# Reordered head, first ratios and low matmuls in a convolutional NNMF kernel

**Profile.** The page is one execution under the profiler, slowest core; times in us unless marked ns, Lnnn a source line. Parts: engine busy times, 40 slices in busy tenths (PEclk is TensorE's granted clock), DMA queues, the critical chain, the costliest instruction groups (busy, mean ns, idle before and its releaser), DMA issues.

```text
span 895.3 us, 17293 instructions; the slowest of 8 cores (891.6 to 895.3 us)
## 1 busy us (share of the span) xinstructions
PE 868.5 (97%) x6642; PEld 429.7 (48%) x6642; DVE 681.2 (76%) x1321; ACT 562.1 (63%) x1061; POOL 493.4 (55%) x521
## 2 busy tenths in 40 slices
PE   9899999999999999999999999999999999999898
PEld 5434544544554454454454454445445545544544
DVE  5977877977877787797787778778779778877731
ACT  2756756856766675685685576567568557656352
POOL 4346655755665665575565566567557556646000
PEclk9999999999999999999999999999999999999999
DMA  4032212211311221231131122122123112212133
GB/s 118 17 99 67 58 40 54 70 36 44 74 49 40 60 58 40 52 73 34 42 75 39 41 69 49 43 59 59 43 48 75 39 40 71 51 41 57 40 109 86
DMA packets 57299, 50.53 MB, mean 56 GB/s; under 512 B 15776, under 2 KB 56832, under 8 KB 57088
## 3 DMA queue, kind: packets, MB, share of 16 engines
q1 hardware_dynamic: 50992, 47.06, 21.2%
q10 hardware_dynamic: 6224, 2.36, 1.2%
HBM read 5.43 MB, written 2.81 MB: 9 GB/s over the span
## 4 chain that ended last, share of the span: by engine, by line
PE 72%; DVE 10%; DMA 6%; ACT 4%; POOL 4%; issue 2%; SPq 1%; DVEq 0%; POOLq 0%
PE ps L509 35%; PE ps L468 27%; DMA h_odd<-h_even 4%; PE ps L454 3%; PE ps L518 2%; DVE h L990 2%; PE ps L552 2%; DVE h L973 2%; POOL h_even L414 2%; DVE ps L987 1%; POOL usum L409 1%; DVE ps L986 1%; POOL xseed L398 1%; PE ps L639 1%; PE ps L624 1%
## 5 line engine op out<-in xcount | busy, mean ns | idle before, releaser
L509 PE MATMUL ps<-r_even,wt_c 128*64 128x392 f32 x1200 | 407.0, 494 | 4.8 <-ACT r_odd L728 3.9
L509 PE MATMUL ps<-r_odd,wt_c 128*64 128x392 f32 x1200 | 407.2, 494 | 0.0
L468 PE MATMUL ps<-h_odd,wt_t 128*64 128x392 f16 (+1 forms) x1728 | 322.8, 344 | 8.6 <-DMA h_odd<-h_even 8.5
L468 PE MATMUL ps<-h_even,wt_t 128*64 128x392 f16 (+1 forms) x1728 | 322.8, 344 | 0.0
L509 PEld LDWEIGHTS ps<-r_even,wt_c 128*64 128x64 f32 x1200 | 161.3, 136 | 201.4 <-issue 181.0
L398 POOL TENSOR_TENSOR xseed<-xn,seed 128x448 f32<-128x448 f32 (+1 forms) x200 | 214.1, 1086 | 76.1 <-ACT seed L718 63.4
L468 PEld LDWEIGHTS ps<-h_odd,wt_t 128*64 128x64 f16 x1728 | 185.2, 109 | 134.8 <-DMA h_odd<-h_even 22.4
L414 POOL TENSOR_TENSOR h_even<-h,h_even 128x392 f16<-128x392 f32 x192 | 167.6, 889 | 61.6 <-ACT h_even L738 61.1
L468 PEld LDWEIGHTS ps<-h_even,wt_t 128*64 128x64 f16 x1728 | 185.2, 109 | 5.9
L973 DVE SCALAR_TENSOR_TENSOR h<-ps,h 128x392 f32<-128x392 f32 x192 | 105.8, 561 | 107.3 <-PE ps L509 107.1
L509 PEld LDWEIGHTS ps<-r_odd,wt_c 128*64 128x64 f32 x1200 | 161.3, 136 | 25.5 <-issue 25.1
(11 more groups left out here) (84 smaller groups left out, 603.2 us busy)
## 6 DMA issues: line engine op xcount, KB each, us to landing
h_odd<-h_even SPq DMA_DIRECT2D x288, 52.5 KB, 2.0
r_odd<-r_even SPq DMA_DIRECT2D x100, 101.5 KB, 2.1
r_odd<-r_even SPq DMA_DIRECT2D x100, 87.0 KB, 2.2
h_odd<-h_even SPq DMA_DIRECT2D x48, 105.0 KB, 2.3
x_res<-in_x_phases_dram SPq DMA_DIRECT2D x1, 1568.0 KB, 8.8
y_scratch<-h SPq DMA_DIRECT2D x2, 784.0 KB, 6.8
m_n<-xn SPq DMA_DIRECT2D x32, 36.8 KB
m_y<-y_scratch SPq DMA_DIRECT2D x8, 147.0 KB
```

What stands on the lines that cost most here:

```text
L468: last = pe.matmul(dst[tile:tile + 64], wt_t[:, w_part, g, kx, :, :] .rearrange("p a b -> p (a b)"), src[:, g, h_part, a:e, col:col + W], ...
L509: last = pe.matmul(dst[tile:tile + 64], wt_c[:, g, kx, :, :].rearrange("p a b -> p (a b)"), src[:, g, a:e, kx:kx + W], start=kx == 0, stop ...
```

**Timings so far.**

| | before |
|---|---|
| time, median of 3 runs (lowest, highest) | 896.72 us (896.44, 896.87) |
| the profiled execution's own time | 897.06 us |
| span of its slowest core (all eight: 891.6 to 895.3) | 895.3 us |
| PE busy | 868.5 us, 97% |
| DVE busy | 681.2 us, 76% |
| ACT busy | 562.1 us, 63% |
| POOL busy | 493.4 us, 55% |
| mean granted PE clock of that core | 0.995 |

**Computes.**

```python
def nnmf_conv2d(x, weight, n_iterations=25, padding=1, groups=4):
    w = jnp.abs(weight);  w = w / (w.sum(axis=(1, 2, 3), keepdims=True) + EPS)
    x = x / (x.sum(axis=1, keepdims=True) + EPS)
    h0 = jnp.full((N, O, H, W), 1.0 / O)
    def body(i, h):
        recon = conv_transpose2d(h, w, padding, groups)
        ratio = x / (recon + EPS)
        h = h * conv2d(ratio, w, padding, groups)
        return h / (h.sum(axis=1, keepdims=True) + EPS)
    return lax.fori_loop(0, 25, body, h0)

x_norm = layernorm_cf(x, ln1_w, ln1_b)                 # x: (8, 96, 56, 56)
x = x + nnmf_conv2d(relu(x_norm), w_nnmf)              # 3x3, 4 groups, 25 iterations
xl = transpose(x, (0, 2, 3, 1))
h = layernorm_last(xl, ln2_w, ln2_b)
xl = xl + (gelu(h @ w1 + b1) @ w2 + b2)
return transpose(xl, (0, 3, 1, 2))
```

**Modification.** It has three parts.

- Head. ACT computes strip B's layernorm seed (`deviation_seed`) before it applies any of strip A's affine; DVE scales strip B before it clears the edge columns of the ratio buffers.
- First iteration. POOL, ACT and DVE take strip B's planes 1 and 2 earlier among strip A's.
- Loop, iterations 1 to 24. On PE the three low steps of strip A's plane 0 come after the high steps of plane 2, not before them.

```diff
@@ POOL, first iteration and loop
-                xseed_step(it, A, 1)
                 if it == 0:
                     xseed_step(it, B, 1)
+                    xseed_step(it, A, 1)
+                    xseed_step(it, B, 2)
                     xseed_step(it, A, 2)
-                    xseed_step(it, B, 2)
                     xseed_step(it, A, 3)
                 else:
+                    xseed_step(it, A, 1)
                     xseed_step(it, A, 2)
@@ PE, loop
                     transposed_high(it, A, 0)
                     transposed_high(it, A, 1)
+                    transposed_high(it, A, 2)
                     transposed_low(it, A, 0)
-                    transposed_high(it, A, 2)
                     transposed_high(it, A, 3)
@@ ACT, head
             squares(LN_X, B, r_size(B), xn_plane)
-            affine(LN_X, A, xn_plane, ACT.Relu, 0, (0, 1))
             deviation_seed(LN_X, B, r_size(B), G_LN1)
-            affine(LN_X, A, xn_plane, ACT.Relu, 0, (2, 3))
+            affine(LN_X, A, xn_plane, ACT.Relu, 0)
@@ ACT, first iteration
                     copy_ratio(it, 0)
+                    recon_seed(it, B, 2)
+                    copy_ratio(it, 1)
                     recon_seed(it, A, 2)
-                    copy_ratio(it, 1)
-                    recon_seed(it, B, 2)
                     recon_seed(it, A, 3)
@@ DVE, head
+            scale_to_unit(LN_X, 1, B, r_size(B), LN1_EPS, xn_plane)
             for col in (0, W + 1):
                 dve.memset(r_even[:, :, :, col:col + 1], 0.0)
                 last = dve.memset(r_odd[:, :, :, col:col + 1], 0.0)
             last.then_inc(r_cleared, 1)
-            scale_to_unit(LN_X, 1, B, r_size(B), LN1_EPS, xn_plane)
@@ DVE, first_ratios
                 ratio(0, B, 0)
+                normalise_x(B, 1)
+                ratio(0, A, 0)
+                newton(0, B, 1)
                 normalise_x(A, 1)
-                ratio(0, A, 0)
-                normalise_x(B, 1)
+                ratio(0, B, 1)
                 newton(0, A, 1)
+                normalise_x(B, 2)
+                ratio(0, A, 1)
+                newton(0, B, 2)
                 normalise_x(A, 2)
-                ratio(0, A, 1)
-                newton(0, B, 1)
-                normalise_x(B, 2)
-                ratio(0, B, 1)
+                ratio(0, B, 2)
                 newton(0, A, 2)
                 normalise_x(A, 3)
                 ratio(0, A, 2)
-                newton(0, B, 2)
                 normalise_x(B, 3)
-                ratio(0, B, 2)
                 newton(0, A, 3)
                 ratio(0, A, 3)
```

**Effect.** The edit saved 0.69% of the run time.

| | before | after |
|---|---|---|
| time, median (lowest, highest) of 6 runs each, same chip | 896.8 us (896.44, 897.03) | 890.68 us (888.01, 892.14) |
| ratio after / before, 95% interval | | 0.9931 (0.992 to 0.9941) |
| profiled execution's own time | 897.06 us | 889.6 us |
| span of its slowest core | 895.3 us (core 1) | 887.7 us (core 3) |
| mean of the eight cores' spans | 893.6 us | 885.0 us |

In some executions the cores of one die show a lower granted clock and the time is over 1.5% longer; those are left out of all ratios and comparisons here.

A forecast was written before the change was run, and what follows sets the result against it. The prediction took PE to bound the loop, so only its waits and clock could be won. Its terms summed as 896.7 - 6 (loop) - 1.3 (first iteration) - 0.4 (head) = 889.0 us, range 886.3 to 892.5.

The forecast's parts named there:

- Loop: Loop, strip A: plane 2's high steps cover the DMA waits, about 7 us gone, 1 us back elsewhere, net -6 us.
- The way to the other side: Loop: plane 0's reconstruction up to 1.07 us later, ACT late, PE pays 0.3 us more than won per iteration; about 899 us.
- First iteration: First iteration: earlier seed, Newton and ratio let strip B's plane 2 copy end some 2 us sooner; net -1.3 us.
- the hand-over: First iteration: plane 2's copy ends sooner, next convolution then waits for plane 3's copy, which DVE advances only about 1.5 us.
- the low clock: First iteration, after PE's 2.10 us wait: mean clock 0.60 for 4 us; about an even chance some such stretch stays.
- Head: Head: strip B's seed and scaling go earlier, its sum comes 0.4 to 0.5 us earlier; -0.4 us.

**Why the prediction was right, and where its terms were off.**

The main cause of the gain: PE is the bound of the loop and stood idle before plane 0's low steps of strip A for the DMA that shifts the low part; moving 1.07 us of ready matmuls in front of them covers that DMA. With only this move the kernel took 893.73 us against 897.6 us, ratio 0.996, and the strip A waits on a core went from 7.6 to 1.4 us. The rest is the first iteration (alone: ratio 0.9973) and a little from the head (alone: 0.9993, within its noise). The three alone multiply to 0.9926, inside the interval of the whole, 0.992 to 0.9941: the parts add up, as far as these intervals can tell.

The prediction said 889.0 us in a range of 886.3 to 892.5, by three terms. The measured time was 890.68 us. The direction and the order of the terms were right, but two sizes were off, in opposite directions (loop 6 us forecast and 3.6 measured alone, first iteration 1.3 and 2.4), and partly cancelled; that the sum came so close is in part luck.

**Loop, said to be worth 6 us (7 us of waits covered, 1 us coming back): over-sized.** Alone it gave 3.6 us on the slowest core and 4.3 us on the mean of the eight cores, from the first to the last channel sum; in the trace of the whole change that stretch shrank by 5.1 us. The waits did go: in the loop, on the mean over cores, PE's idle time in strip A behind the DMA of h's low part went from 7.9 to 1.1 us. But two things stand between a row of waits and the time. First, such a wait costs about 0.1 us less than its number. In the kernel before, an undisturbed iteration takes 31.66 us on PE, and one with a wait of 0.92 us took 32.48:

```profile
350.10 0.88 PE L525 MATMUL ps<-usum,negones 128*64 128x392 f32 x4
354.59 0.36 PE L468 MATMUL ps<-h_odd,wt_t 128*64 128x392 f16 x1 [0.92 <-DMA h_odd<-h_even]
382.58 0.88 PE L525 MATMUL ps<-usum,negones 128*64 128x392 f32 x4
```

(382.58 - 350.10 = 32.48, that is 0.82 more; with a wait of 1.19 us it was 1.09 more.) Strip A had 107 of these waits on the eight cores, 13 a core, and kept 22, so by estimate 1.1 of the 6.8 us were never there to win. Second, the later end of plane 0's reconstruction is not free: by the next point it took back 0.8 us a core in the kernel after and 1.4 us with the loop's move alone. That leaves 4.9 us, against the 5.1 measured.

**The way to the other side (plane 0's reconstruction ends up to 1.07 us later, ACT's in-order queue takes strip B's high parts late; priced at 0.3 us in each iteration more than is won, 899 us): the mechanism is real, its price was wrong.** The sum was wrong too: 24 times 0.3 is 7.2 us, and 896.7 + 7.2 - 1.3 - 0.4 is 902.2 us, not 899. And it is not a small toll on all iterations but a step. Here is the one iteration in which it struck on core 3 of the kernel after, PE, ACT, POOL and DVE in the timeline:

```profile
414.87 0.36 PE L469 MATMUL ps<-h_odd,wt_t 128*64 128x392 f16 x1 [0.15 <-DMA h_odd<-h_even]
...
415.61 0.59 ACT L712 ACTIVATE seed<-ps,guard 128x392 f32<-128x392 f32 x1 [0.17 <-PE ps L469]
...
416.69 2.56 POOL L414 TENSOR_TENSOR h_even<-h,h_even 128x392 f16<-128x392 f32 x3 [0.31 <-ACT h_even L738]
...
416.53 0.27 DVE L1000 COPY h_odd<-h_even 64x392 f16<-64x392 f16 x1
...
417.43 0.27 DVE L996 COPY h_odd<-h_even 64x392 f16<-64x392 f16 x1
417.71 0.82 DVE L1000 COPY h_odd<-h_even 64x392 f16<-64x392 f16 x1
418.57 0.81 DVE L996 COPY h_odd<-h_even 64x392 f16<-64x392 f16 x1
419.39 0.97 DVE L1000 COPY h_odd<-h_even 64x392 f16<-64x392 f16 x1
...
426.47 0.54 PE L510 MATMUL ps<-r_even,wt_c 128*64 128x392 f32 x1 [1.01 <-ACT r_odd L728]
```

and the same place one iteration earlier, 31.66 us before, where nothing happened, POOL and DVE:

```profile
383.85 2.62 POOL L414 TENSOR_TENSOR h_even<-h,h_even 128x392 f16<-128x392 f32 x3 [1.28 <-ACT h_even L738]
386.99 0.96 POOL L414 TENSOR_TENSOR h_even<-h,h_even 128x392 f16<-128x392 f32 x1 [0.53 <-ACT h_even L738]
...
384.87 0.89 DVE L1000 COPY h_odd<-h_even 64x392 f16<-64x392 f16 x1
...
386.66 0.27 DVE L1000 COPY h_odd<-h_even 64x392 f16<-64x392 f16 x1
386.96 0.27 DVE L996 COPY h_odd<-h_even 64x392 f16<-64x392 f16 x1
387.25 0.82 DVE L1000 COPY h_odd<-h_even 64x392 f16<-64x392 f16 x1
```

A DMA wait of only 0.15 us makes ACT wait 0.17 us for the reconstruction, and with that the order of two engines flips. POOL forms the low parts behind ACT's high parts. One iteration earlier it began strip B's second low part at 384.74 us, just ahead of DVE's copy (384.87), and the copy took 0.89 us. Here POOL has to wait 0.31 us and comes at 416.69 us, behind DVE's copy (416.53), which takes only 0.27 us. So DVE is 0.6 us early with the product of plane 3, ACT with its high part, and POOL has no pause of 0.53 us before its last low part: its instructions follow each other without a gap, just when DVE wants to make its shift copies. Now each copy lasts until a POOL instruction ends (0.82, 0.81 and 0.97 us here, 1.02 and 0.97 us for the next pair at 421.47, where one iteration earlier only one of the same five took more than 0.27). DVE ends the last of them 2.1 us later than in the iteration before, its ratio and ACT's copy of it come late, and PE waits 1.01 us. That iteration took 33.31 us, 1.65 more than the rest.

It happened once on four of the eight cores of the kernel after, and with the loop's move alone seven times on the eight cores. In the ten other cases the rows name no DMA wait in front, but rows name a wait only from 0.15 us on. The single instructions show that it was the same DMA all eleven times: PE's first low step of plane 0 began 4.58 to 4.75 us behind the start of the iteration's channel sum, where the undisturbed ones have 4.42. In the other 357 of iterations 1 to 23 of these two kernels it began by 4.57 us, and none of them was struck. So the kernel after stands some 0.15 us from the edge. The kernel before shows the same flip in seven iterations, with DMA waits of 1.03 to 1.20 us, but no wait for the ratio copy behind it, since PE itself had lost more than 1 us there.

With plane 0's low steps moved one place further, to behind plane 3's high steps as well, it struck in every iteration: 33.36 us in place of 31.66, 927.5 us in all. So this path costs 1.5 to 1.7 us in an iteration that it strikes and nothing in the others. Against the kernel before, that kernel's loop took 33 us more, 1.4 us an iteration more than it won, not 0.3: a delay of 1.07 us is nearly free, one of 2.1 us is ruinous.

The Trainium skill, page "SBUF — State Buffer", section "Who interferes with whom", says that VectorE copies in a two-port mode and GpSimd instructions take a shared pair of ports for a whole instruction, and the one that comes second is blocked until the first ends. The trace agrees: the copies end at 418.53, 419.38 and 420.36 us, each within 0.15 us behind the end of a POOL instruction. That these copies run in such a mode is inferred from this and not seen in a run.

**First iteration, said to be worth 1.3 us: under-sized; it gave 2.4 us alone.** The prediction saw the hand-over (plane 2's copy sooner, then a wait for plane 3's copy). It let DVE advance plane 3's copy by only about 1.5 us; counted from the first convolution, ACT began it at 10.50 us in place of 12.49 on the mean of the eight cores, 2.0 us sooner. It also read the waits on a core whose slow clock hid the one for plane 3, and gave the low clock an even chance to stay. These are the waits of PE in the kernel before on core 0, whose clock did not fall:

```profile
49.53 0.54 PE L509 MATMUL ps<-r_even,wt_c 128*64 128x392 f32 x1 [2.10 <-ACT r_odd L728]
52.76 0.54 PE L509 MATMUL ps<-r_even,wt_c 128*64 128x392 f32 x1 [1.02 <-ACT r_odd L728]
```

So 2.10 + 1.02 = 3.12 us of waiting at full clock became 0.62 + 0.51 = 1.13, a gain of 2.0 us by the order alone: first convolution to first channel sum went from 17.2 to 15.2 us. On the five cores where the clock fell it had taken 17.64 to 17.85 us, and the other 0.45 to 0.65 us is the clock. In this stretch the clock stayed at full speed on all eight cores in each of the three kernels with the new order. DVE lost its 1.03 us idle, as said, because ACT makes the seed of strip B's plane 2 earlier.

**Head, said to be worth 0.4 us: somewhat under-sized in the trace, not resolved in the time.** With the head's orders alone DVE's inverse of strip B's sum came at 32.65 us instead of 33.38 on the mean of the eight cores, 0.7 us earlier, and the first convolution started 0.7 us earlier; the time fell by 0.6 us with an interval that includes nothing.

**What to carry to other kernels.**

Where an in-order engine waits for a DMA, ready work of its own placed in front of the wait covers it; read what the moved step released for the others first, since a result that comes one place later may be harmless and two places later cost more than everything gained. Price such a path by how its consumers fall against each other (here POOL's run against DVE's copies), not only by the delay itself, and ask how far the schedule stands from the place where two of them change order. When a wait shows on the core with a low clock, read the same place on a core at full clock, where the next wait in line is visible. And take gains from several cores and several runs: the mean of the eight cores fell by 8.6 us in the two profiled executions, the slowest core by 7.6, and the medians of six runs by 6.1.

**What the runs showed of the hardware.**

The same wait of 2.1 us at the same place of the first iteration was followed by a low clock on some cores and not on others: of the eight cores it was five in the kernel before, six with only the head's orders changed, four with only the loop's move. What decided between the cores stays open. Behind waits of 0.6 and 0.5 us it stayed at full speed on all 24 cores of the three kernels with the new first iteration. Start-to-start times of the convolution's pairs doubled at the low clock, core 1 of the kernel before, PE:

```profile
51.38 0.86 PE L509 MATMUL ps<-r_even,wt_c 128*64 128x392 f32 x1
52.03 0.86 PE L509 MATMUL ps<-r_even,wt_c 128*64 128x392 f32 x1
...
54.44 0.49 PE L509 MATMUL ps<-r_even,wt_c 128*64 128x392 f32 x1
54.77 0.49 PE L509 MATMUL ps<-r_even,wt_c 128*64 128x392 f32 x1
```

0.65 us and 0.33 us from start to start, the two levels of 1.2 and 2.4 GHz. The Trainium skill, page "TensorE: Matmul & The Clock Gate", section "What's actually happening", says that there are only these two; the rows agree. The low clock cost only about half a microsecond of the 3.4 us that it lasted (50.8 to 54.2 us on core 1), because PE would otherwise have waited 1.02 us for the next copy.

A DVE copy of 64x392 f16 takes 0.27 us by itself and 0.81 to 1.02 us while POOL's instructions follow each other without a gap; five such copies in place of one are what turned a delay of 0.17 us into one of 1.65 us.
